# ScalarE's eviction of transposed differences moved between a head's two pairs of exponentials, and TensorE's first attention written out without a loop

**Profiler page.** The page is one execution under the profiler, slowest core; times in us unless marked ns, Lnnn a source line. Parts: engine busy times, 40 slices in busy tenths (PEclk is TensorE's granted clock), DMA queues, the critical chain, the costliest instruction groups (busy, mean ns, idle before and its releaser), DMA issues.

```text
span 1369.2 us, 30270 instructions
## 1 busy us (share of the span) xinstructions
PE 1277.4 (93%) x10004; PEld 1220.5 (89%) x10004; DVE 1060.2 (77%) x2550; ACT 789.8 (58%) x2574; POOL 412.0 (30%) x325
## 2 busy tenths in 40 slices
PE   5999999999999999999799978989999987999998
PEld 5999999899998999999688867888888876999997
DVE  4778888688887878888656659999999984666665
ACT  4555555555555565555434448889899982333333
POOL 3433416051331606143344431333212223111211
PEclk9999999999999999999999979999999998999999
DMA  6510101000000100001332254444344400001101
GB/s 232 154 56 3 42 1 43 3 24 20 24 20 3 43 1 24 20 24 66 96 93 69 63 153 132 140 130 126 115 115 146 139 23 24 24 24 35 33 23 39
DMA packets 51252, 87.20 MB, mean 64 GB/s; under 512 B 4944, under 2 KB 25728, under 8 KB 51104
## 3 DMA queue, kind: packets, MB, share of 16 engines
q1 hardware_dynamic: 45552, 64.24, 15.6%
q0 software_dynamic: 5456, 21.61, 5.1%
q10 hardware_dynamic: 144, 0.02, 0.0%
HBM read 58.44 MB, written 30.02 MB: 65 GB/s over the span
## 4 chain that ended last, share of the span: by engine, by line
PE 68%; ACT 10%; DVE 10%; issue 6%; POOL 3%; DMA 2%; SPq 0%; DVEq 0%; ACTq 0%; POOLq 0%
PE bank L1419 58%; PE bank L1517 4%; ACT pt_f L824 3%; ACT work L824 3%; DVE nmax L1223 3%; ACT raw L833 1%; PE bank L1433 1%; PE bank L1410 1%; PE bank L1637 1%; DVE work L1243 1%; DMA v<-stack_rows 1%; PE bank L1715 1%; DVE spare L979 1%; DMA stack_rows<-qk 1%; ACT qk L784 1%
## 5 line engine op out<-in xcount | busy, mean ns | idle before, releaser
L539 POOL TENSOR_TENSOR raw<-raw 128x624 f32<-128x624 f32 x105 | 164.8, 1569 | 345.4 <-DVE raw L1074 341.6
L1419 PE MATMUL bank<-h,W 128*128 128x256 f32 x1728 | 241.5, 291 | 8.7 <-DVE h L995 6.8
L1419 PEld LDWEIGHTS bank<-h,W 128*128 128x128 f32 x1728 | 220.7, 195 | 9.7 <-issue 4.4
L740 ACT ACTIVATE ot<-bank 128x256 fp32r<-128x256 f32 x128 | 49.3, 385 | 199.3 <-PE bank L1419 199.3
L1419 PE MATMUL bank<-h_work,W 128*128 128x256 f32 x1032 | 142.5, 287 | 10.6 <-issue 6.6
L1223 DVE TENSOR_REDUCE nmax<-bank 128x2 f32<-128x256 f32 (+1 forms) x256 | 129.3, 547 | 13.3 <-PE bank L1623 13.3
L1419 PEld LDWEIGHTS bank<-h_work,W 128*128 128x128 f32 x1032 | 128.5, 190 | 11.9 <-issue 11.9
L745 ACT ACTIVATE bank<-bank,nmax 128x256 f32<-128x256 f32 x256 | 114.2, 446 | 16.4 <-DVE nmax L1056 15.2
L1419 PE MATMUL bank<-pt,W 128*128 128x256 f32 x816 | 120.2, 285 | 1.7 <-DVE pt L1351 0.7
L824 ACT ACTIVATE work<-bank,nmax 128x128 f32<-128x128 f32 (+1 forms) x256 | 106.8, 465 | 22.5 <-DVE nmax L1223 22.4
L1419 PE MATMUL bank<-qk 128*128 128x256 f32 x768 | 114.8, 286 | 4.6 <-DVE work L1081 4.5
(11 more groups left out here) (193 smaller groups left out, 3082.5 us busy)
## 6 DMA issues: line engine op xcount, KB each, us to landing
stack_rows<-qk SPq DMA_DIRECT2D x64, 256.0 KB, 3.0
x_cur<-x_steps SPq DMA_DIRECT2D x32, 256.0 KB, 3.0
W<-stack_rows SPq DMA_DIRECT2D x16, 512.0 KB, 4.1
spare<-x_steps POOLq DMA_DIRECT2D x25, 256.0 KB, 3.2
raw<-wqkv SPq DMA_DIRECT2D x12, 512.0 KB, 4.5
x_steps<-xn SPq DMA_DIRECT2D x24, 256.0 KB, 2.2
v<-stack_rows SPq DMA_DIRECT2D x32, 128.0 KB, 4.2
W<-stack_rows SPq DMA_DIRECT2D x32, 128.0 KB, 4.5
```

Of the source, the lines that this page charges most:

```text
L539: nc.gpsimd.tensor_tensor(decoded, decoded, entries(j), ALU.add).then_inc(pchain, 1)
L740: nc.scalar.activation(ot[:, n % 4, 0, :], bank[4][:, 0:T], ACT.Copy).then_inc(o_hi, 1)
L1419: ins = nc.tensor.matmul(ps, w(j, wp), m(j, mp), start=(first and j == 0 and a == 0), stop=(last and j == n - 1 and a == 2), **kw)
```

**Old kernel.**

| what | value |
|---|---|
| median of three runs | 1370.07 us |
| the profiled execution | 1370.72 us, span 1369.2 us, mean granted clock 0.981 |
| busy over the span: TensorE, VectorE, ScalarE, GpSimd | 1277.4, 1060.2, 789.8, 412.0 us |
| busy in 100 to 590 us (first attention): TensorE, VectorE, ScalarE | 484.7, 402.8, 274.8 of 490 us |
| busy in 590 to 760 us (end of it, feed-forward): the same | 152.6, 120.5, 81.0 of 170 us |
| busy in 800 to 1,060 us (differential attention): the same | 234.1, 237.8, 226.8 of 260 us |

**Reference program.**

```python
# layer 0: attention with 16 heads of 128, then a gated feed-forward layer (inner size 688, weights looked up in a table of 16)
attn = softmax(q @ k.T * 128**-0.5); x = x + ga * ((attn @ v) @ w_out)
x = x + gb * ((silu(h @ gate.T) * (h @ up.T)) @ down.T)

# layer 1: differential attention, 16 heads, two q/k pairs of size 8 per head, causal
A1 = causal_softmax(q1 @ k1.T * 8**-0.5) @ v
A2 = causal_softmax(q2 @ k2.T * 8**-0.5) @ v
diff = A1 - lam * A2
diff = (1 - LAMBDA_INIT) * diff / sqrt(mean(diff**2) + 1e-5)
x = x + ga * (diff @ Wproj)

# layer 1: 8 experts, the best 2 per token by the router's softmax, weighted
x = x + gb * sum_e(combine[:, e] * ((silu(g_e) * u_e) @ w2_e.T))
```

**Modification.** The diff has four parts. ScalarE copies bank 4 between the exponentials of t = 0 and of t = 1. TensorE's first attention is written out for all batches. In the feed-forward part VectorE splits the next batch's input at k = 4, and TensorE transposes it after the first product of the down matrix. GpSimd waits in each batch of the feed-forward part until the next input is split, before it clears a block and splits weights.

```diff
@@ GpSimd, feed-forward part
             for b in range(B):
-                rstd_stage(B + b + 1)
                 if b < B - 1:
+                    rstd_stage(B + b + 1)
                     next_input(b + 1)
-                else:
-                    pool.wait_ge(xn_ok, at(xn_ok, 2 * B))
-                link(nc.gpsimd.memset(zeros[b].bitcast(F32), 0.0))
+                pool.wait_ge(h_ok, at(h_ok, B + b + 1))
+                if b == B - 2:
+                    rstd_stage(2 * B)
+                if b == 0:
+                    link(nc.gpsimd.memset(zeros[B - 1].bitcast(F32), 0.0))
+                if b < B - 1:
+                    link(nc.gpsimd.memset(zeros[b].bitcast(F32), 0.0))
+                if b == B - 2:
+                    pool.sem_inc(zero_ok, 1)
                 job(b)
-            pool.sem_inc(zero_ok, 1)
@@ ScalarE, differential attention
             def head_step(b, i, cur=True, prev=True, following=True):
+                def turned(n):
+                    act.wait_ge(t_full, at(t_full, b, n))
+                    act.wait_ge(av_done, at(av_done, b, n - 2))
+                    nc.scalar.activation(ptf[:, n % 2, :], bank[4][:, 0:384], ACT.Copy).then_inc(t_ok, 1)
+
+                n = i - 3
                 if cur:
                     act.wait_ge(e_max, at(e_max, b, i))
                     for t in range(TT):
+                        if t == 1 and (n >= 0 or prev):
+                            turned(n)
                         keys = (t + 1) * P
                         for m in range(2):
                             last = nc.scalar.activation(pc(i)[:, m, t * P:t * P + keys],
@@
                         last.then_inc(e_exp, 1)
-                n = i - 3
-                if n >= 0 and cur or n < 0 and prev:
-                    act.wait_ge(t_full, at(t_full, b, n))
-                    act.wait_ge(av_done, at(av_done, b, n - 2))
-                    nc.scalar.activation(ptf[:, n % 2, :], bank[4][:, 0:384], ACT.Copy).then_inc(t_ok, 1)
+                if not cur and n < 0 and prev:
+                    turned(n)
@@ VectorE, feed-forward part
-                if k == FK - 1 and cur and not final:
+                if k == 4 and cur and not final:
                     prep_low(b + B + 1, dst=coming)
@@ TensorE, first attention
-            with pe.Fori(1, B - 1, 2) as b:
-                for side in (1, 0):
-                    for i in range(H0):
-                        head_step(b + 1 - side, i, h=h_sides[side])
-            for i in range(H0):
-                head_step(B - 1, i, h=h_sides[1])
+            for b in range(1, B):
+                for i in range(H0):
+                    head_step(b, i, h=h_sides[b % 2])
@@ TensorE, feed-forward part
-                if k == (0 if final else 3) and cur:
+                if k == 0 and final:
                     prep(b + B + 1, xn_early, bank[4])
                 if k in (2, 3) and final:
                     narrow(0, k - 2, first=True, h=h_early)
                 if k == 3 and cur:
                     down(b, 0)
+                if k == 3 and cur and not final:
+                    prep(b + B + 1, xn_early, bank[4])
                 if k >= 3 and cur:
                     down(b, k - 2)
```

**After the run.** Run time stayed within half a per cent, down by 0.41%.

The changed kernel takes 1364.04 us (median of six runs, 1361.98 to 1365.56) beside 1369.39 us before (median of six, 1368.28 to 1372.97). The ratio is 0.9959 with a 95% interval of 0.9945 to 0.9973. It is 5.4 us faster. The forecast was 1353 us with a range of 1340 to 1363.

The account below looks back on a forecast made before the run. TensorE was taken as the nearest bound where the change acts, with all three engines full in the differential attention. Gains of 5 + 6 + 6 = 17 us gave 1353 us, range 1340 to 1363 us.

Parts of the forecast that it names:

- The range's slow end: Whole kernel: 1363 us if the differential attention gives nothing and the rest gives half.
- First attention, forecast -5 us: First attention: TensorE written out without jumps loses two waits of "issue" between loop passes, 5.2 us, counted as 5 us.
- Feed-forward part, forecast -6 us: Feed-forward part: most of TensorE's 9.9 us of waits for split and normalised rows lie open; 6 us counted.
- what is given back: Feed-forward part: VectorE's split ahead of chunk 4's product and GpSimd's later work return some gain, leaving 6 of 9.9 us.
- Differential attention, forecast -6 us: Differential attention: TensorE's 16.8 us of waits for the copy out of bank 4 should go; 6 us counted as gained.
- The way to slower that was named: Differential attention: VectorE's reciprocal waits 0.5 us longer for each of 64 head pairs, 32 us; about 1385 us; slower 0.06.

**Why the prediction was wrong.**

**The main cause.** The change is two gains and one loss, and the loss was forecast as a gain: 17 us faster was forecast, 5.4 us was measured. Moving ScalarE's copy of the transposed differences between a head's two pairs of exponentials costs 13 us: with that copy alone put back the kernel took 1350.8 us instead of 1364.0 us, and with the copy alone moved in the kernel before it took 1382.9 us instead of 1370.3 us. So without the copy's move the rest of the change is worth about 19.5 us. The copy put in front delays the second pair by one copy, some 0.4 to 0.5 us, and by any wait for TensorE's transposes, which now stands ahead of that pair in ScalarE's order (0.4 us lie between the start of the copy and that of the next exponential; ScalarE waited 14.4 us for transposes in the attention, 4.3 us before). Most of the cost arises at two heads of sixteen. Heads 13 and 15 use a bank of scores that TensorE writes again only two heads later, where the other heads have three or four, so TensorE's next scores wait directly for their second pair: 0.91 and 0.94 us in a batch, where with the copy put back they waited not at all and 0.43 us. With the copy last at just these two heads the kernel took 1354.0 us; with it last at six other odd heads it took 1361.9 us. That the short reuse of the bank is what makes these two heads dear rests on the waits in the trace; another plan of the banks was not tried. That the measured time lies only 1 us beyond the range of 1340 to 1363 us is chance: two gains, larger than forecast in the traces, hid most of a loss that it did not have. (The range's slow end, nothing from the differential attention and half of the rest, comes to 1363 us by half of the 15.1 us of waits in the other two parts; by half of the 11 us that were counted there it is 1364.6 us.)

**First attention, forecast -5 us: right, too small.** TensorE's loop over pairs of batches was expected to lose its two waits between passes, 5.2 us. They are gone, and the stretch up to the end of that part is 8.1 us shorter. About 7 of these lie at the two jumps: from one split of the next input to the next, the batch with a jump took 81.3 us before (250.95 to 332.28) and 78.0 us after (249.86 to 327.82). The term left out is TensorE's clock, which in this execution fell to half behind both waits. The first of the two waits, in the order of time of the kernel before:

```profile
260.25 1.73 PE L1419 MATMUL bank<-h_work,W 128*128 128x256 f32 x12 [2.70 <-issue]
```

The windows of the same kernel around it (stretch, its length, busy us and instructions of TensorE's matmuls and weight loads, VectorE, ScalarE and GpSimd, then granted clock, DMA share, GB/s):

```profile
258.00:260.00 2.00, 0.00 (x0) 0.00 (x0) 1.48 (x4) 1.02 (x4) 0.00 (x0) 1.00 0.00 0
260.00:262.00 2.00, 1.75 (x13) 1.75 (x14) 0.06 (x1) 0.00 (x0) 0.00 (x0) 0.93 0.05 12
262.00:264.00 2.00, 2.00 (x11) 2.00 (x11) 0.69 (x1) 0.60 (x1) 0.00 (x0) 0.50 0.01 4
```

TensorE stood idle, then ran at half its clock and issued 11 matmuls in 2 us. The Trainium skill (page "TensorE: Matmul & The Clock Gate", section "Part 1: The HAM clock gate (the "warmup" mystery)") says that an idle TensorE falls from 2.4 to 1.2 GHz and that there are only these two levels. The trace agrees: 0.50 in that window, 1.00 before it.

Not every such wait ends so. The kernel before with ScalarE's copy alone moved runs the same loop here, with waits of 2.4 and 2.8 us between passes, and its clock stayed at 1.00 (the same columns):

```profile
260.00:262.00 2.00, 2.00 (x18) 2.00 (x19) 0.00 (x0) 0.41 (x1) 0.00 (x0) 1.00 0.05 12
262.00:264.00 2.00, 2.00 (x17) 1.93 (x16) 1.39 (x2) 0.36 (x2) 0.00 (x0) 1.00 0.01 4
```

Its two batches with a jump took 79.6 and 80.0 us, and its first attention ended at 664.3 us, where the kernel before ended at 667.2 us and the kernels without the loop at 658.1 to 660.4 us. So with the clock at 1.00 the loop costs about the 5 us of the forecast, and some 3 us of the 8.1 us come from the half clock behind the jumps in the profiled execution of the kernel before.

**Feed-forward part, forecast -6 us: right, mis-sized by half.** The waits for the split of the next input, 7.8 us, and part of those for the normalised rows were to shrink, with something given back by VectorE's earlier split and GpSimd's later work. In the trace the part is 13.2 us shorter, and nothing was given back: all 7.8 us for the split went, while the waits for the normalised rows stayed (2.3 us before, 2.5 after). TensorE's idle time fell by 9.9 us and its busy time, for the same 904 matmuls, by 3.3 us, which was not traced further. The term that was mis-sized is what is given back: the forecast took the split's own duration as fixed and GpSimd's delay as a cost. The first half of the split took 1.51 us beside GpSimd's subtraction, here in the kernel before, and 0.43 us in the changed kernel, where GpSimd stands idle:

```profile
696.39 1.34 POOL L577 TENSOR_TENSOR W<-raw,W 128x512 fp32r<-128x512 f32 x1
696.51 1.51 DVE L993 CAST h<-h_f 128x512 fp32r<-128x512 f32 x1
```

Put back one at a time, with TensorE's later transposes kept, GpSimd's order cost 3.2 us of that part and the old place of the split 4.9 us; with all three old it was 12.7 us longer. So most of the gain is there with either of the two; what the later transposes bring by themselves no run shows. With GpSimd's old order the earlier split did give something back: TensorE waited 4.8 us for VectorE's product of the chunk, against 0.4 us in the kernels before and after. The Trainium skill (page "GPSIMD Engine Reference", section "8. Key points") says that GpSimd shares its SBUF interfaces with VectorE and contends with instructions in a two-port mode or with two SBUF inputs. The trace agrees for the half with two SBUF inputs: with GpSimd's old order put back it took 1.67 us beside GpSimd's subtraction, and 0.69 us alone in the changed kernel.

**Differential attention, forecast -6 us: wrong in sign.** The waits for the copy did go, from 21.4 to 0.6 us. The step that failed was to count 6 us of TensorE's waits for the copy (16.8 us in the stretch that was read) as gained: it subtracted a wait of TensorE without asking which wait would end last in its place. The scores' waits for exponentials rose from 6.2 to 27.4 us, and the product with the values waited 6.3 us for their copy (with the copy last at heads 13 and 15 it still did, and the part was 8.6 us shorter, so the scores' waits are what counts). The part grew from 326.9 to 336.8 us.

**The way to slower that was named** had the right delay, one copy on the second pair, and the wrong engine. It charged VectorE's reciprocals. Their waits did grow, from 5.5 to 21.6 us, but they are mostly slack: with the copy last at heads 13 and 15 the reciprocals still waited 15.5 us and the attention was 8.6 us shorter all the same. The semaphore that the second pair raises has two readers, VectorE's reciprocals and TensorE's next scores in the same bank; the forecast followed VectorE's and left out TensorE's, which the plan of the score banks makes tight at two heads.

**The clock as a rival cause of the loss.** After the change the attention has more stretches at half clock (0.94 granted on average, 0.97 before), mostly behind head 4, where two of TensorE's waits stand close together. It is the smaller part: TensorE's busy time there rose by 4.2 us (292.7 to 296.8), and with the copy last at the six other odd heads it was back to 293.9 us at 0.96 with the part still 335.8 us long.

**What to carry to other kernels.**

When an instruction is moved forward in an engine's order, list every reader of what now comes later, and for each the shortest distance to the next use of its buffer; an uneven rotation (here three banks, but two heads at the seam of a batch) can set the price. A wait that a view shows may be subtracted only as far as the next wait behind it: 21.4 us of waits in the kernel before cost less than the 27.4 us that took their place. Put each part of a joint change back alone before judging it, because two gains hid a loss of 13 us here.

**What the runs showed that was not expected.**

What a jump of TensorE's loop costs depends on the clock behind it. In the kernel before, with 2.7 and 2.5 us of idle time and behind each a stretch at half clock (0.50 in 262 to 264 us and again in 420 to 422 us), each batch with a jump took about 3.3 us longer than the same batch written out (78.0 us). In the kernel before with the copy alone moved, with 2.4 and 2.8 us of idle time and the clock at 1.00 behind both, it took 1.6 and 2.1 us longer.

In one place the clock fell behind two waits of under a microsecond each, close together: the scores of head 5 waited 0.78 us and the product with the values 0.92 us. The windows of the kernel after (same columns) around them:

```profile
1000.00:1002.00 2.00, 1.22 (x10) 1.02 (x10) 2.00 (x6) 1.35 (x6) 0.75 (x1) 1.00 0.29 66
1002.00:1004.00 2.00, 1.08 (x7) 0.85 (x7) 1.93 (x6) 2.00 (x10) 1.03 (x1) 0.86 0.16 66
1004.00:1006.00 2.00, 2.00 (x11) 2.00 (x11) 2.00 (x6) 1.37 (x6) 0.00 (x0) 0.50 0.00 0
```

One batch earlier the same two waits (0.77 and 0.91 us) left the clock at 1.00, and that batch took 40.1 us where the next took 40.8 us.
